# The two contraction chunks of x become its even and its odd columns

### What is the reference?

```python
# x (64, 64, 256), cond (64, 128), down_project (256, 64), up_project (64, 256), all float32
def adapter(x, cond, down_project, down_gamma, down_beta, up_project, up_gamma, up_beta):
    dg, db = cond @ down_gamma, cond @ down_beta          # (64, 64)
    ug, ub = cond @ up_gamma, cond @ up_beta              # (64, 256)
    w_down = down_project[None] * dg[:, None, :] + db[:, None, :]
    act = relu(einsum('bsd,bdh->bsh', x, w_down))
    w_up = up_project[None] * ug[:, None, :] + ub[:, None, :]
    up = einsum('bsh,bhd->bsd', act, w_up)
    return x + (up + x)
```

### What does the change do?

Chunk c of d is now the columns d with d % 2 == c, and no longer columns 128 c to 128 c + 127. Partition p of `dp_sb` holds the rows 2p and 2p + 1 of `down_project`, which lie side by side in memory: 128 pieces of 512 bytes in place of 256 pieces of 256 bytes. The stationary operand of each transpose is read with a step of two float32 elements (8 bytes). All other instructions stay, and so do the counts, the sizes and the order.

```diff
         STEPS = range(NG + 1)
+        x_chunks = x_sb[:, :, :].rearrange("p s (d c) -> p s d c", c=DC)
         condT_cols = condT[:, :, :].rearrange("c b k -> c (b k)")
...
                     sp.dma_start(down_cond[:, 1, :], down_beta).then_inc(down_cond_in, 16)
-                    sp.dma_start(dp_sb[:, :, :], down_project.rearrange("(c p) h -> p c h", p=P)).then_inc(dp_in, 16)
+                    sp.dma_start(dp_sb[:, :, :], down_project.rearrange("(p c) h -> p c h", c=DC)).then_inc(dp_in, 16)
...
                             last = nc.tensor.transpose(xT_ps[:, r, at:at + HALF],
-                                                       x_sb[rows, 2 * FIRST[g] + i, c * P:(c + 1) * P],
+                                                       x_chunks[rows, 2 * FIRST[g] + i, :, c],
                                                        ident[rows, rows])
```

### What does the profiler show before the change?

One profiled execution on the slowest core, in us unless ns is written; L12 is line 12 of the kernel. 1 busy time (PEld: TensorE's weight loads), 2 busy tenths in 40 slices (PEclk: granted clock), 3 DMA queues, 4 the chain that ended last, 5 costly groups with the idle time before them and its releaser, 6 DMA issues.

```text
span 45.2 us, 1104 instructions
## 1 busy us (share of the span) xinstructions
PE 34.7 (77%) x391; PEld 25.0 (55%) x391; DVE 28.5 (63%) x51; ACT 27.1 (60%) x70; POOL 25.7 (57%) x32
## 2 busy tenths in 40 slices
PE   0999994799999999999999999999998509100000
PEld 0997683087888765766866866766894205000000
DVE  2001142233797971964989989999969997996000
ACT  0290507040697999099299799779959659760000
POOL 3200004001219773492890998998998999999100
PEclk9999999999999999999999999999999999855555
DMA  0298998999999994600603300460470560471992
GB/s 0 56 287 169 308 267 261 314 335 326 384 352 424 397 373 174 254 2 0 246 0 118 114 0 7 199 265 0 178 286 14 207 265 0 167 297 58 402 373 94
DMA packets 4261, 9.01 MB, mean 199 GB/s; under 512 B 992, under 2 KB 1440, under 8 KB 4256
## 3 DMA queue, kind: packets, MB, share of 16 engines
q1 hardware_dynamic: 3872, 8.75, 53.4%
q10 hardware_dynamic: 384, 0.20, 1.9%
HBM read 4.75 MB, written 4.19 MB: 198 GB/s over the span
## 4 chain that ended last, share of the span: by engine, by line
PE 37%; POOL 14%; DMA 11%; issue 10%; ACT 8%; SPq 6%; POOLq 4%; ACTq 0%
PE down_ps L357 19%; DMA x_sb<-in_x 11%; PE up_ps L375 10%; POOL out_sb L150 9%; ACT ub_part L204 8%; PE xT_ps L340 7%; POOL down_sum L143 5%; POOLq L38 4%; SPq L120 3%; SPq L114 2%; SPq L116 1%; SPq L117 1%; ACT act_sum L195 0%; POOLq L148 0%; ACTq L194 0%
## 5 line engine op out<-in xcount | busy, mean ns | idle before, releaser
L150 POOL TENSOR_TENSOR out_sb<-out_sb,ub_part 128x512 f32<-128x512 f32 x15 | 19.1, 1278 | 2.0 <-ACT ub_part L204 1.8
L143 POOL TENSOR_TENSOR down_sum<-scaled 128x128 f32<-128x128 f32 (+1 forms) x11 | 6.4, 581 | 13.6 <-DVE scaled L250 13.6
L204 ACT ACTIVATE ub_part<-ugb,act_sum 128x256 f32<-128x256 f32 x30 | 13.0, 499 | 0.0
L270 DVE SCALAR_TENSOR_TENSOR out_sb<-x_sb,up_ps 128x512 f32<-128x512 f32 x16 | 10.7, 682 | 1.4 <-ACT act_sum L195 1.4
L180 ACT ACTIVATE xT<-xT_ps 128x512 f32<-128x512 f32 (+1 forms) x11 | 8.7, 792 | 4.7 <-PE xT_ps L340 4.7
L375 PE MATMUL up_ps<-up_sb,act 64*128 64x257 f32 x64 | 9.9, 414 | 1.8 <-DVE out_sb L270 1.8
L264 DVE TENSOR_TENSOR up_ps<-up_ps,ugb 128x512 f32<-128x512 f32 x16 | 10.6, 696 | 0.6 <-PE up_ps L375 0.5
L357 PE MATMUL down_ps<-xT,dp_sb 128*64 128x128 f32 (+1 forms) x88 | 9.4, 333 | 0.0
L357 PE MATMUL down_ps<-xT,ones 128*64 128x128 f32 (+1 forms) x88 | 8.9, 321 | 0.0
L250 DVE TENSOR_TENSOR scaled<-down_ps,coef 128x256 f32<-128x256 f32 (+1 forms) x11 | 6.0, 544 | 4.2 <-PE down_ps L357 4.0
L375 PEld LDWEIGHTS up_ps<-up_sb,act 64*128 64x128 f32 x64 | 5.2, 185 | 5.5 <-ACT act L188 3.9
(11 more groups left out here) (18 smaller groups left out, 6.1 us busy)
## 6 DMA issues: line engine op xcount, KB each, us to landing
x_sb<-in_x SPq DMA_DIRECT2D x5, 512.0 KB, 8.7
out<-out_sb SPq DMA_DIRECT2D x5, 512.0 KB, 2.6
x_sb<-in_x SPq DMA_DIRECT2D x6, 256.0 KB, 5.3
out<-out_sb SPq DMA_DIRECT2D x6, 256.0 KB, 2.2
up_sb<-in_L_cond_up_project ACTq DMA_DIRECT2D x2, 64.0 KB, 3.7
up_cond<-in_L_cond_up_gamma SPq DMA_DIRECT2D x1, 128.0 KB, 3.8
up_cond<-in_L_cond_up_beta SPq DMA_DIRECT2D x1, 128.0 KB, 4.3
dp_sb<-in_L_cond_down_project SPq DMA_DIRECT2D x1, 64.0 KB, 3.7
```

Of the source, the lines that this page charges most:

```text
L143: nc.gpsimd.tensor_tensor(down_sum[:, g % 2, 0:cols], scaled[:, g % 2, 0:cols], scaled[:, g % 2, cols:2 * cols], ALU.add).then_inc(down_su ...
L150: nc.gpsimd.tensor_tensor(out_sb[:, tiles, :], out_sb[:, tiles, :], ub_part[:, n % 4], ALU.add).then_inc(out_ready, 1)
L204: nc.scalar.activation(ub_part[:, n % 4, j, :], ugb[:, 1, :], ACT.Copy, scale=act_sum[:, n % 4, j:j + 1]).then_inc(ub_part_ready, 1)
L270: nc.vector.scalar_tensor_tensor(out=out_sb[:, tiles, :], in0=x_sb[:, tiles, :], scalar=2.0, in1=up_ps[:, n % 2, :, 0:D], op0=ALU.mult, op ...
```

### How long did it take before?

| what | value |
|---|---|
| time, median of 3 runs (lowest, highest) | 46.88 us (46.87, 47.0) |
| time of the profiled execution | 47.25 us |
| its span | 45.2 us |
| TensorE (PE) matmul, weight load (PEld) | 34.7 us busy (77%), 25.0 us (55%) |
| VectorE (DVE), ScalarE (ACT), GpSimd (POOL) | 28.5, 27.1, 25.7 us busy |
| DMA | 4261 packets, 9.01 MB, mean 199 GB/s |
| granted clock of TensorE | 1.00 up to 37 us, 0.63 on average from there to the end |

### What was expected?

The prediction took loading of x to bound the kernel until 9.1 us, then TensorE to about 26 us, then ScalarE and GpSimd. Sum: 46.88 - 0.15 (fewer packets) + 0.02 (stepped loads) = 46.75 us, range 46.45 to 47.3 us.

### What happened to the run time?

New time over old: 1.0549, so slower.

| | before | after |
|---|---|---|
| time, median (lowest to highest) | 46.88 us (46.47 to 47.0) | 49.36 us (49.28 to 49.48) |
| time of the profiled execution, its span | 47.25 us, 45.2 us | 49.37 us, 47.3 us |
| TensorE matmul, weight load busy | 34.7, 25.0 us | 37.9, 29.1 us |
| VectorE, ScalarE, GpSimd busy | 28.5, 27.1, 25.7 us | 28.6, 27.4, 25.6 us |

The changed kernel is slower: ratio 1.0549, 95% interval 1.0481 to 1.0617, about 2.5 us. TensorE's busy time grew by 3.2 us in matmuls and 4.1 us in weight loads, that of every other engine by about 0.3 us or less.

A forecast was written before the change was run, and what follows sets the result against it.

The forecast's parts named there:

- TensorE is the chain from 9.1 us to about 26 us, with the transposes as pieces of it: From 9.1 to about 26 us TensorE was said to work without a gap, eight transposes taking 0.47 us of that chain.
- The stepped load costs nothing, or a few nanoseconds that mostly hide below the matmuls: Transposes of x: 128 weight loads, 45 ns each under matmuls of 49 ns, would barely slow; 0.02 us in the sum.
- If the read halves the load's rate, 0.25 us more for eight transposes and 49.7 us in all: Rival on transposes: eight loads take 0.72 us, not 0.47 us, twelve times; about 49.7 us; slower by over 0.3%: chance 0.21.
- The load of down_project in half as many packets saves 0.15 us: Queue ahead of the x transfer: 128 of 256 packets go, up to 0.29 us; half taken, off the wait until 9.1 us.

### Why was the prediction wrong?

The prediction said 46.75 us, 46.45 to 47.3 us; the changed kernel took 49.36 us, 5.5% above the kernel before (interval 4.8 to 6.2%).

**The main cause** is the step of 8 bytes in the stationary operand of the transposes of x. With it a weight load of 128 columns took 213 ns and not 138 ns (medians), and sixteen transposes on the chain of waits mostly took 0.90 us and not 0.49 us. With the step alone the kernel took 49.07 us against 46.61 us (ratio 1.0519, interval 1.0458 to 1.058). With the other load of `down_project` alone it took 46.59 us against 46.61 us (1.0021, 0.9977 to 1.0064). With the step in half of the transposes it took 48.1 us against 46.89 us.

Point by point:

- *TensorE is the chain from 9.1 us to about 26 us, with the transposes as pieces of it.* Right, and it is why the loss reached the end: seven pieces with 96 transposes grew from 3.35 to 5.59 us, 2.24 us more, where the medians lie 2.5 us apart and the spans of the two traces 2.1 us. After the change the chain stays on TensorE longer, up to 35.7 us in the trace, where before it went over to ScalarE and GpSimd at 25.9 us. That isn't what costs: in the trace with the step alone it went over at 27.7 us, and that kernel lost as much. One thing was otherwise: the wait ahead of the transposes ended with a transfer of x before, and in the changed kernel with one of `up_cond` (4.46 us) and two products on it.
- *The stepped load costs nothing, or a few nanoseconds that mostly hide below the matmuls.* This is the step that failed. It rested on no row: nothing in the trace of the kernel before has a stepped stationary operand of TensorE. And the rows spoke against the hiding. The loads were busy 45 ns each and the matmuls 49 ns each, so a load had some 4 ns of room by these averages; the changed kernel then showed 73 ns a load (9.3 us for 128) and 23 ns more for each transpose on the chain. The term in the sum was 0.02 us, and with the step alone it measured 2.5 us (49.07 us against 46.61 us).
- *If the read halves the load's rate, 0.25 us more for eight transposes and 49.7 us in all.* This was named as the strongest way to the other side and is what happened. Within a stretch of sixteen, pairs of loads that had begun about 62 ns apart began about 120 ns apart. The size came near partly by luck. The estimate set 90 ns a load, 0.72 us for eight, against the 0.47 us of the first piece and took the difference twelve times. But that piece wasn't typical: the second eight took 0.24 us before, and pieces of sixteen mostly 0.49 us; with the step the second eight took 0.41 us and sixteen 0.90 us, 56 ns a transpose and not 90. Both sides of the difference were too long, and 3.0 us stood where 2.24 us were measured. This case lay outside the range, and everything slower by over 0.3% had a chance of 0.21, too little for a step whose only support was an expectation.
- *The load of down_project in half as many packets saves 0.15 us.* The packets went (3872 to 3744 in the queue). No gain could be measured: the run with this part alone bounds it to 0.1 us at best. The transfer landed after 3.0 us there and after 3.3 us in the changed kernel, but kernels with the old load showed anything from 3.3 to 4.3 us, so a difference of a tenth of a microsecond drowns in how the start of an execution varies.

What the step's size does: a step of 16 bytes gave 215 ns a load and ratio 1.044 (interval 1.0354 to 1.0526), as dear as one of 8 bytes. So from a step of two elements to one of four the price doesn't grow with the memory that a load crosses; it is there as soon as the elements aren't neighbours. Larger steps weren't measured. The Trainium skill, SBUF — State Buffer, section Specifications (TRN2), says that SBUF has lines of 16 bytes and needs two or more hits on each for full bandwidth. By that rule a float32 step of 8 bytes, with two hits in a line, would have been free and one of 16 bytes dear; for TensorE's weight loads the trace doesn't agree, with 213 ns and 215 ns, and the measurement decides.

Left open: why a plain load has the shorter time, so the cause is shown as the step in these loads and not further down. A stepped load of `down_project` (64 columns, 128 partitions) took 138 ns against 137 ns and moved no time (ratio 0.9993, interval 0.9944 to 1.0042). Columns, partitions and the length of the products around it differ from the transposes at once, so which of them makes the step free there wasn't told apart. The long products may simply have hidden a slower load: pairs of their records followed each other at 109 ns with the step and without.

### What carries over to other kernels?

Before giving TensorE a stationary operand with a step, compare the busy time of its weight loads with that of the matmuls that they feed: where the two are level, as in transposes with 64 moving columns (45 ns and 49 ns here), most of what is added to the loads is paid (here 28 ns more busy time a load and 23 ns more a transpose), and with TensorE as the chain it is paid to the end. Here a layout saved 128 small packets, from which no gain could be measured, and made each of 128 loads 75 ns longer. To price such a rival, take the pieces of the chain one by one: the first was the longest for its number of transposes. An assumption that no row carries should widen the range as far as its rival's price, above all when it sits on the chain.

### What did the runs show of the hardware that was not expected?

- A float32 weight load of 64 partitions by 128 columns took 138 ns plain, 213 ns with a step of 2 elements and 215 ns with a step of 4.
- Sixteen such loads in a row took 0.40 us longer with the step. They begin in pairs, one for each half of the partitions; by their single starts in the traces, a pair began 60 to 66 ns after the one before it (117 to 123 ns with the step), the first pairs of the stretch left out. Two stretches of the timeline, of the kernel before and of the changed kernel (start us, us, what):

```profile
21.55 0.73 PEld L340 LDWEIGHTS xT_ps<-ident,x_sb 64*128 64x128 f32 x16
```

```profile
22.78 1.13 PEld L341 LDWEIGHTS xT_ps<-ident,x_sb 64*128 64x128 f32 x16
```

- The step costs by the load: with it in half of the transposes sixteen of them took 0.66 us, between 0.49 and 0.90 us.
- The same step in a moving float32 operand cost far less: with every second column read by the products with `down_project` and with ones, a group of eight products of 128 columns took 1.06 us and not 1.02 us, and the kernel 1.3% longer (47.37 us against 46.61 us, interval of the ratio 1.0059 to 1.0199).
